# A relational graph layer: other tiles fetched row by row by SyncE, wider register loads, VectorE's block work dealt out over tiles

## The diff under test

The list of tiles that SP fetches goes from 19 tiles of blocks' middle (tile 8; five of them shared, with GpSimd fetching 126, 124, 127, 112 and 64 of their 128 rows) to 18 whole tiles, each tile 6 of its block, spread over blocks 6 to 47 at distances of two or three blocks. The last tile, of 10 rows, stays on the list. SP loads 32 offsets at a time into registers of their own in place of 16, and `snap(reg, donate=True)` uses the loaded register itself where `snap` copied it. On VectorE the one-hots of nodes and types, which stood together at tiles 4 and 13, stand at tiles 3 and 4 and at tiles 11 and 12, and the two copies that clear the ring, together at tile 14, stand at tiles 13 and 14.

```diff
--- before.py
+++ after.py
@@ -35,7 +35,7 @@
 COLS_T = TILES + TPB
 POS = 20
 POS_LOAD = 4
-ROW_LOAD = 16
+ROW_LOAD = 32
 ROUND_SHIFT = 10
 ROUND_MULT = -(-(1 << ROUND_SHIFT) // SEGS)
 assert all(b * ROUND_MULT >> ROUND_SHIFT == b // SEGS for b in range(BLOCKS + 1))
@@ -68,9 +68,8 @@
 FREE_W = 25
 PLAIN_BLOCKS = 5
 PLAIN = PLAIN_BLOCKS * TPB
-POOL_PART = {9: 126, 18: 124, 27: 127, 36: 112, 45: 64}
-BY_ROW = [i * TPB + TPB // 2 for i in sorted([*range(7, BLOCKS - 1, 3), *POOL_PART])] + [-(-E // P) - 1]
-BY_BOTH = {i * TPB + TPB // 2: n for i, n in POOL_PART.items()}
+ROW_TILE = 6
+BY_ROW = [(6 + j * 41 // 17) * TPB + ROW_TILE for j in range(18)] + [-(-E // P) - 1]
 BY_ROW_BUFS = 8
 ROW_BYTES = 2 * D * 4
 X_ROWS = N // P
@@ -273,7 +272,6 @@
         by_row_cleared = sem("by_row_cleared")
         by_row_src_loaded = sem("by_row_src_loaded")
         by_row_ready = sem("by_row_ready")
-        both_landed = {t: sem(f"both_landed{t}") for t in BY_BOTH}
         by_row_landed = [sem(f"by_row_landed{j}") for j in range(len(BY_ROW))]
         gathered = [sem(f"gathered{k}") for k in range(TPB)]
         types_ready = sem("types_ready")
@@ -331,13 +329,9 @@
 
             return min(P, E - t * P)
 
-        def first_by_row(t):
-
-            return BY_BOTH.get(t, 0)
-
         def gathers_through(t):
 
-            return t + 1 - len([n for n in BY_ROW if n <= t and n not in BY_BOTH])
+            return t + 1 - len([n for n in BY_ROW if n <= t])
 
         def group_of(t):
 
@@ -464,18 +458,20 @@
                         stage_load(n + 2)
                 for h in range(2):
                     sp.wait_ge(staged[h], len(range(h, STAGES, 2)) * 16)
-                index = [sp.alloc_register(f"sp_row{n}") for n in range(ROW_LOAD)]
                 sp.wait_ge(by_row_ready, 1)
                 for j, t in enumerate(BY_ROW):
                     if j >= BY_ROW_BUFS:
                         sp.wait_ge(tile_done, BY_ROW[j - BY_ROW_BUFS] + 1)
-                    for n, p in enumerate(range(first_by_row(t), rows_in_tile(t))):
-                        if n % ROW_LOAD == 0:
-                            m = min(ROW_LOAD, rows_in_tile(t) - p)
-                            sp.load(index[0:m], by_row_at[j:j + 1, p:p + m])
-                        at = sp.snap(index[n % ROW_LOAD])
-                        sp.dma_start(by_row[p:p + 1, j % BY_ROW_BUFS].rearrange("p c d -> p (c d)").bitcast(U8),
-                                     x_bytes[:, bass.ds(at, ROW_BYTES)]).then_inc(by_row_landed[j], 16)
+                    for first in range(0, rows_in_tile(t), ROW_LOAD):
+                        ps = range(first, min(first + ROW_LOAD, rows_in_tile(t)))
+                        index = [sp.alloc_register(f"sp_row{j}_{p}") for p in ps]
+                        sp.load(index, by_row_at[j:j + 1, ps[0]:ps[-1] + 1])
+                        for p, reg in zip(ps, index):
+                            at = sp.snap(reg, donate=True)
+                            sp.dma_start(by_row[p:p + 1, j % BY_ROW_BUFS].rearrange("p c d -> p (c d)").bitcast(U8),
+                                         x_bytes[:, bass.ds(at, ROW_BYTES)]).then_inc(by_row_landed[j], 16)
+                        for reg in index:
+                            sp.free_register(reg)
 
             def g_load(t):
                 if not isinstance(t, int):
@@ -502,15 +498,6 @@
 
 
             def gather(t):
-                if t in BY_BOTH:
-                    j, n = BY_ROW.index(t), BY_BOTH[t]
-                    if j >= BY_ROW_BUFS:
-                        pool.wait_ge(tile_done, BY_ROW[j - BY_ROW_BUFS] + 1)
-                    pool.indirect_dma_start(
-                        by_row[0:n, j % BY_ROW_BUFS].rearrange("p c d -> p (c d)").bitcast(F32), None, x_parts,
-                        bass.IndirectOffsetOnAxis(ap=src[0:n, t:t + 1], axis=0), engine_sem=gather_issued).then_inc(
-                            both_landed[t], 16)
-                    return
                 if t in BY_ROW:
                     return
                 k = t % TPB
@@ -815,15 +802,23 @@
                 nc.vector.tensor_scalar(hot[:, buffer], iota[:], key_f[:, column(t)], None, ALU.is_equal).then_inc(
                     hot_ready, 1)
 
-            def one_hot_types(i, h):
+            def types_span(i, h):
 
                 ks, t = HALVES[h], i * TPB + HALVES[h][0]
                 n = len(ks)
                 ts = slice(t, t + n) if isinstance(t, int) else bass.ds(t, n)
-                at = slice(ks[0], ks[0] + n)
+                return n, ts, slice(ks[0], ks[0] + n)
+
+            def one_hot_nodes(i, h):
+
+                n, ts, at = types_span(i, h)
                 nc.vector.tensor_tensor(
                     hot_node[:, at], iota[:, 0:WIN].unsqueeze(1).to_broadcast([P, n, WIN]),
                     rel_f[:, ts].unsqueeze(2).to_broadcast([P, n, WIN]), ALU.is_equal)
+
+            def one_hot_types(i, h):
+
+                n, ts, at = types_span(i, h)
                 nc.vector.tensor_tensor(
                     hot_type[:, at, 0:R], iota[:, 0:R].unsqueeze(1).to_broadcast([P, n, R]),
                     typ_f[:, ts].unsqueeze(2).to_broadcast([P, n, R]), ALU.is_equal).then_inc(types_ready, 1)
@@ -876,7 +871,7 @@
                     ring[:, :, bass.ds(head, WIN)], ring[:, :, bass.ds(head, WIN)],
                     ring[:, :, bass.ds(tail + BLOCK, WIN)], ALU.add).then_inc(merged, 1)
 
-            def clear(i):
+            def clear_head(i):
 
                 if known(i, 2):
                     dve.wait_ge(merged, i - 1)
@@ -884,6 +879,10 @@
                     dve.wait_ge(agg_ready, 2 * (i - 2) + 1)
                 old = seg_start(dve, i - 2)
                 nc.vector.tensor_copy(ring[:, :, bass.ds(old, WIN)], zeros[:])
+
+            def clear_tail(i):
+
+                old = seg_start(dve, i - 2)
                 nc.vector.tensor_copy(ring[:, :, bass.ds(old + BLOCK, WIN)], zeros[:]).then_inc(cleared, 1)
 
             def step(i, tiles, sums, late, fin):
@@ -897,12 +896,18 @@
                             ahead, j = pair_ahead(i, k, LOW_AHEAD)
                             if isinstance(ahead, int) and ahead < PLAIN_BLOCKS:
                                 low(ahead, j)
+                        if k == 3:
+                            one_hot_nodes(i, 1)
                         if k == 4:
                             one_hot_types(i, 1)
+                        if k == 11 and known_less(i, LAST):
+                            one_hot_nodes(i + 1, 0)
+                        if k == 12 and known_less(i, LAST):
+                            one_hot_types(i + 1, 0)
+                        if k == 13 and known_less(i, LAST):
+                            clear_head(i)
                         if k == 14 and known_less(i, LAST):
-                            clear(i)
-                        if k == 13 and known_less(i, LAST):
-                            one_hot_types(i + 1, 0)
+                            clear_tail(i)
                         if isinstance(i, int) and k in STAGE_AT.get(i, ()):
                             stage_low_part(stage_of(i, k))
                         start = window(dve, regs, i, k)
@@ -929,6 +934,7 @@
                     finish(LAST, k, last_fin_ps, LAST_ROWS)
 
             def in_order():
+                one_hot_nodes(0, 0)
                 one_hot_types(0, 0)
                 for t in range(AHEAD):
                     one_hot(t, t % HOTS)
@@ -1015,9 +1021,7 @@
                                          hot_node[:, n % TPB], start=True, stop=True)
                 if not known_less(i, PLAIN_BLOCKS) or not isinstance(i, int):
                     if t in BY_ROW:
-                        pe.wait_ge(by_row_landed[BY_ROW.index(t)], (rows_in_tile(t) - first_by_row(t)) * 16)
-                        if t in BY_BOTH:
-                            pe.wait_ge(both_landed[t], 16)
+                        pe.wait_ge(by_row_landed[BY_ROW.index(t)], rows_in_tile(t) * 16)
                     else:
                         pe.wait_ge(gathered[k], gathers_into(k, t) * 16)
                 elif k % 2 == 0:
```

## The program it belongs to

```python
N, E, D, R = (6250, 106250, 128, 40)     # nodes, edges, width, relations
# src, dst: int32 [E], sorted by dst; edge_type: int32 [E]; relation_weights [R, D, D]
deg = max(segment_sum(ones(E), dst, N), 1);  norm = deg ** -0.5
seg = dst * R + edge_type
S   = segment_sum(x[src], seg, N * R).reshape(N, R, D)
cnt = segment_sum(ones(E), seg, N * R).reshape(N, R)
agg = einsum('nrd,rdf->nf', S, relation_weights) + cnt @ rFeatures
h   = agg * norm[:, None]
out = layernorm(x + relu(h + h @ loop_weight))
```

## Where the time went without the edit

| quantity | value |
|---|---|
| median of 3 runs | 1675.71 us (1661.02 to 1676.11) |
| the profiled execution: time, span | 1661.95 us, 1660.1 us |
| mean granted clock of TensorE | 0.828 |
| busy: PE, PEld, VectorE, ScalarE, GpSimd | 64%, 57%, 44%, 32%, 49% of the span |
| mean busy share of the 16 DMA engines at 400 to 500 us | 0.25 |
| PE waits for DMA x_out<-x_parts (the rows by SP) | 348.3 us in 14 waits, the longest 53.0 us |
| PE waits for VectorE's hot_type (L827) | 21.8 us in 10 waits |
| chain that ended last, by line | SP L477 37%, L476 11%, L475 7%; issue 35% |
| row DMAs of SP | 1889 |
| first matmul on a tile fetched by SP (block 7's) | at 239.0 us |

### Profiler output for the unedited kernel

The page is one execution under the profiler, slowest core; times in us unless marked ns, Lnnn a source line. Parts: engine busy times, 40 slices in busy tenths (PEclk is TensorE's granted clock), DMA queues, the critical chain, the costliest instruction groups (busy, mean ns, idle before and its releaser), DMA issues.

```text
span 1660.1 us, 31214 instructions
## 1 busy us (share of the span) xinstructions
PE 1055.1 (64%) x6713; PEld 940.3 (57%) x6713; DVE 729.8 (44%) x2590; ACT 532.2 (32%) x1137; POOL 809.0 (49%) x831
## 2 busy tenths in 40 slices
PE   1469888686583855838657484784837737377078
PEld 0259787575473754727557374673726636376068
DVE  4458555454252542525435254452534524355044
ACT  1337333343241432414324132331423313233033
POOL 7662656465362653626536264463634626356040
PEclk9979798888786987869879787886878969798589
DMA  6431333232131321313213132231312313123020
GB/s 191 155 114 34 94 87 91 75 87 85 47 89 39 93 78 47 90 39 91 81 50 94 45 90 69 67 91 45 88 56 67 93 40 91 56 79 90 6 70 24
DMA packets 66376, 125.34 MB, mean 76 GB/s; under 512 B 18074, under 2 KB 37996, under 8 KB 66184
## 3 DMA queue, kind: packets, MB, share of 16 engines
q0 software_dynamic: 38384, 101.36, 21.4%
q1 hardware_dynamic: 13768, 15.61, 3.0%
q10 hardware_dynamic: 14032, 6.35, 1.3%
HBM read 113.63 MB, written 9.60 MB: 74 GB/s over the span
## 4 chain that ended last, share of the span: by engine, by line
SPq 56%; issue 35%; PE 3%; DVE 1%; another core or an unknown queue 1%; ACT 0%; DVEq 0%; DMA 0%; ACTq 0%
SPq L477 37%; SPq L476 11%; SPq L475 7%; PE agg_ps L1039 1%; PE win_ps L1027 1%; PE win_ps L1112 1%; ACT ring L614 0%; DVE hot L815 0%; DVE ring L917 0%; SPq L437 0%; DVEq L916 0%; DMA x_out<-x_parts 0%; DVE rows L811 0%; DVE x_out L804 0%
## 5 line engine op out<-in xcount | busy, mean ns | idle before, releaser
L524 POOL DMA_INDIRECT rows<-x_parts,src x726 | 715.8, 986 | 764.1 <-PE win_ps L1027 479.7
L614 ACT COPY ring<-win_ps 128x451 f32 x831 | 465.8, 560 | 1021.0 <-PE win_ps L1027 537.1
L1039 PEld LDWEIGHTS agg_ps<-ring,w 128*128 128x128 f32 x3936 | 616.1, 209 | 132.2 <-issue 84.3
L1039 PE MATMUL agg_ps<-ring,w 128*128 128x128 f32 x3936 | 633.7, 294 | 75.1 <-issue 73.5
L1027 PE MATMUL win_ps<-hot,rows 128*128 128x480 f32 x1622 | 593.5, 455 | 38.1 <-issue 28.5
L917 DVE TENSOR_TENSOR ring<-ring,win_ps 128x41 f32 x831 | 187.3, 225 | 898.2 <-ACT ring L614 799.6
L815 DVE TENSOR_SCALAR hot<-iota,key_f 128x480 fp32r<-128x480 f16 x831 | 392.6, 473 | 2.4 <-issue 2.2
L1027 PEld LDWEIGHTS win_ps<-hot,rows 128*128 128x128 f32 x1622 | 278.3, 210 | 53.3 <-issue 38.1
L1027 PE MATMUL win_ps<-hot,x_out 128*128 128x480 f32 x40 | 20.3, 602 | 348.3 <-DMA x_out<-x_parts 348.3
L1027 PEld LDWEIGHTS win_ps<-hot,x_out 128*128 128x128 f32 x40 | 8.8, 274 | 349.6 <-DMA x_out<-x_parts 349.6
L1014 PEld LDWEIGHTS win_ps<-hot_node,hot_type 128*128 128x128 bf16 x831 | 78.5, 104 | 156.0 <-issue 107.0
(11 more groups left out here) (90 smaller groups left out, 281.3 us busy)
## 6 DMA issues: line engine op xcount, KB each, us to landing
x_out<-x_parts SPq DMA_DIRECT2D x1889, 1.0 KB
rows<-x_parts,src POOLq DMA_INDIRECT x726
x_parts<-x_out SPq DMA_DIRECT2D x12, 512.0 KB
x_in<-x SPq DMA_DIRECT2D x12, 256.0 KB
out<-out_sb ACTq DMA_DIRECT2D x48, 64.0 KB
x_blk<-x ACTq DMA_DIRECT2D x47, 64.0 KB
w<-relation_w SPq DMA_DIRECT2D x8, 320.0 KB
raw<-x,src POOLq DMA_INDIRECT x85
```

Of the source, the lines that this page charges most:

```text
L524: pool.indirect_dma_start(rows[0:n, k].rearrange("p c d -> p (c d)").bitcast(F32), None, x_parts, bass.IndirectOffsetOnAxis(ap=src[0:n, t: ...
L614: nc.scalar.copy(ring[:, :, bass.ds(start + 1, WIN - 1)], win_ps[bank_of(t)][:, :, 1:WIN]).then_inc(copied, 1)
L1039: ins = nc.tensor.matmul(sums_of(c), w[:, r, :], ring[:, r, bass.ds(seg, BLOCK)], start=(r == 0), stop=(r == COLS - 1))
```

## Forecast, written ahead of the run

The prediction took SP's row fetching, one DMA at a time, as the bound. It summed 209 us to the first row tile, 1054 of gaps, 176 of waits and 56 after the last row tile to 1495, say 1500 us, range 1410 to 1600.

## Timing with the edit

Change in run time: -6.1%.

The changed kernel takes 1567.7 us (median of 10 runs, 1557.23 to 1578.22), the kernel before 1668.11 us (10 runs). The ratio is 0.9394, 95% interval 0.936 to 0.9429: 6% faster.

What follows compares the result with a forecast made beforehand.

Steps and rivals of the forecast that it cites:

- SP's instruction stream sets the time: Middle of the kernel: SP, fetching rows of whole tiles one DMA at a time, is the bound; TensorE waits 348.3 us for it.
- Counting instructions, two for three: SP's row loop: two instructions a row for three, so (0.95 - 0.08) x 2/3 + 0.05 = 0.63 us with TensorE running.
- the waits for row tiles: TensorE at SP's tiles: 30 rows left in a gap cost some 11 us, in about 16 gaps, 176 us in all.
- the added rows: SP's list of tiles: the change raises the rows SP fetches to 2314 from 1889.
- the first row tile: TensorE at block 6's tile 6: reached at about 209 us, with SP's first tile there at 188.
- TensorE's own pace: TensorE between row tiles: 17 gaps of 2.4 blocks, 62 us each, 1054 us in the sum.
- behind the last row tile: End of the kernel: it follows the last row tile by about 56 us, for 79 before the change.
- the pace while TensorE is held: SP's rows while TensorE waits for them: 0.35 us a row after the change, for about 0.50 before.
- the pace with TensorE running: SP's rows while TensorE works: 0.63 us a row after the change, for about 0.95 before.
- VectorE's part: The dealt-out one-hots on VectorE: save at most the 22 us TensorE waits for them, mostly hidden while SP bounds.
- The rival by which the slow stretches keep their price: SP's slow stretches don't shrink: 2314 rows at 0.78 us end near 1920 us, kernel near 1975; slower had chance 0.07.

## Looking back

### Why the prediction was right in direction and range, and 68 us off in its middle

The prediction said 1500 us, 1410 to 1600, and faster with a chance of 0.91. Measured were 1567.7 us, a ratio of 0.939.

**SP's instruction stream sets the time: right.** The prediction took SP, which issues one DMA for each row of its tiles, as the bound, because TensorE stood still for those tiles for 348.3 us in the kernel before. After the change it stands still for 249.6 us and SP is still in the chain that ended last with 59%.

**The main cause is the dropped copying move.** Each row had three instructions on SP, two moves and a DMA; now it has two. With the move put back into the changed kernel it took 1865.4 us (one run), 1.094 of the kernel before on the same chip, so that the gain turns into a loss; with the move alone dropped from the kernel before, the time fell to 0.869 (0.865 to 0.873). The move's median of 34 ns was no measure of its price: while TensorE runs, SP goes much of the time in steps of 0.7 us with one to three instructions each, and there a move counts like a DMA. Counting instructions, two for three, as the prediction did, gave 0.63 us a row with TensorE running; measured was 0.66 (0.93 before). That it came so near is in part luck: with the move alone dropped the same count gives (0.93 - 0.08) x 2/3 + 0.08 = 0.65 us, and 0.72 was measured, on a chip 2% slower.

**The new list of tiles is a cost, and it eats more than half of the gain.** It raises SP's rows from 1889 to 2314. With the old list and all the rest of the change the ratio was 0.858 (0.855 to 0.862), where the whole change has 0.939, so the new list costs 9%: the waits for row tiles are 109.3 us with the old list and 249.6 us with the new one. The prediction had the added rows in its sum, but did not say what the sum says of them: as long as TensorE is held for SP, a row more costs what it takes SP to fetch it then. At 0.46 us, the pace over the waits, 425 rows would be 194 us by this estimate, and 140 us of waiting were measured. It fits that with the old list TensorE first waits for a row tile at 554 us and with the new one at 338 us: until then added rows cost nothing. What the new places of the tiles do beside the added rows was not tried apart.

**The step that was mis-sized: the waits for row tiles.** The prediction gave 16 waits of 11 us, 176 us in all. There were 15 of 16.6 us on average, 249.6 us; that difference of 74 us is more than the whole miss of 68 us between its sum of 1495 us and the span of 1562.9 us. Its other terms held: the first row tile at 208.3 us (209 predicted), 1048.7 us of TensorE's own pace (1054), 56.4 us behind the last row tile (56).

The difference came from two things. The first is the pace while TensorE is held: 0.35 us a row was put in, by taking two thirds of what was left of 0.50 us without the loads (which gives 0.33), and over the waits 0.46 us was measured (0.42 in stretches inside them). There steps of over 0.5 us are 50 of 210 us (632 of 919 with TensorE running), so most instructions cost their own durations and one of three less is not a third less: the DMA's 0.22 us stays, and the load takes 2.12 us for 32 registers against 1.23 us for 16, so it costs 0.066 us a row and not the 0.05 that was put in. With GpSimd's gathers left out, and no such step at all, a row still took 0.395 us. The second, smaller one is the pace with TensorE running, 0.66 for 0.63 us. With both, TensorE's own 61.7 us of a gap between two row tiles leave 128 - 61.7 / 0.66 = 34.5 rows, and these take 34.5 x 0.46 = 15.9 us, near the 16.6 measured, so the two paces account for the miss.

The Trainium skill, on the page "Runtime: NRT & Kernel Launch" (section "Instruction fetch mechanics"), gives about 200 ns a register for the instruction TENSOR_LOAD, "even for bulk", over an uncached bus (AXI). The loads here read SBUF, and that figure does not hold for them: the trace has 1.23 us for 16 registers and 2.12 us for 32, (2.12 - 1.23) / 16 = 0.056 us for each further one. With loads of 16 in the changed kernel the ratio was 0.945 (0.941 to 0.949); its interval overlaps that of the changed kernel, so the wider loads give little, at most 1.4%.

**VectorE's part was called mostly hidden; it is about 1.3%.** The prediction gave it at most 22 us, mostly hidden behind SP. With the one-hots and the clearing copies put together again the ratio was 0.952 (0.948 to 0.956) for 0.939, which is some 22 us of the kernel before's 1668 and no less than that bound, and TensorE waited 47 us for the one-hots where it waits 0.5 us in the changed kernel. Why so little of it is hidden stays open. By the paces such a wait would let SP catch up by two thirds (0.42 / 0.65), which leaves about 16 us lost, an estimate; but the waits for SP's tiles did not shrink in that run, they were 287.9 us for 249.6, on another chip. The old list gives a check: from the move alone dropped (0.869) to that with the wider loads and VectorE's work dealt out (0.858) it is 1.2%.

**What makes SP slow while TensorE runs** the prediction left open. It is GpSimd's gathers: with them left out from block 5 on, and every other engine at work, SP took 0.395 us a row (one run). By which path they slow SP's stream (its instructions, the DMA engines or a port) was not tried.

The rival by which the slow stretches keep their price whatever the number of instructions, 1975 us, would have needed 0.78 us a row; measured were 0.61 over the whole stream.

### What to carry to other kernels

Where an engine's own instruction stream is the bound, count its instructions for each unit of work, and look at the longest durations of a cheap instruction rather than at its median: a register copy of 34 ns was worth 13% here. When such a stream gets cheaper, give it more work only as far as the waits for it have gone: the waits of TensorE for SP's tiles were still 146 us with the move alone dropped, and the list with 425 rows more came with 140 us more of waiting. Treat the parts of a change apart, as the best version here (ratio 0.858) took all of it but the new list.

### What the runs showed of the hardware

- GpSimd's indirect gathers slow SP's instructions, plain register moves among them: 0.66 us a row with TensorE running, when GpSimd is at work for 58 to 61% of the time (two stretches), 0.42 us in two stretches in which TensorE is held and GpSimd is at work for 14 and 20%, 0.395 us with no gathers at all. The DMA engines were far from full: in the changed kernel the queue with SP's rows took 3.3% of their time and the gathers 22.6%.
- The Trainium skill, on the page "DMA: Bandwidth & Descriptors" (section "Issuing engines are not separate DMA queues"), calls the time on the sequencer to start a DMA usually small beside the DMA itself. Here is a case where it counts: for rows of 1 KB SP's stream took 0.61 us a row and set the time of the whole kernel, with the queue of these rows at 3.3% of the DMA engines' time.
- Without the gathers TensorE did 751 matmuls in the 100 us from 200 us on at a granted clock of 1.00, the 2.4 GHz level throughout; the kernel before did 523 there at 0.86 (the line below: start and end of the window, its us, busy times and counts of PE, PEld, DVE, ACT and POOL, granted clock, DMA share, GB/s). So the gathers hold the pace of the blocks between two row tiles as well, and TensorE, VectorE and ScalarE can do the same work faster. How much of it goes through the lower clock was not tried.

```profile
200.00:300.00 100.00, 84.62 (x523) 76.14 (x523) 54.73 (x196) 40.10 (x86) 62.92 (x64) 0.86 0.31 90
```
